# Row-max matmuls on the other half of the array, and the bf16 splits on GpSimd

## What was changed

Row-max chunk n takes the half 1 - n % 2 in place of n % 2 (its matmul and the place of its result both follow from this). The five steps of each split of queries and keys move, unchanged, from the queue of VectorE to that of GpSimd, at the same places of the list; GpSimd waits for the cleared operands, and VectorE waits, before it writes new queries or keys, for the split of the old.

```
--- before.py
+++ after.py
@@ -313,7 +313,7 @@
 
             lt, rest = divmod(n, A_PER_UNIT // LT)
             hh, rest = divmod(rest, 2 * FULL_CHUNKS)
-            return lt, hh, rest // 2, rest % 2
+            return lt, hh, rest // 2, 1 - rest % 2
 
         def slot(*item):
 
@@ -467,11 +467,35 @@
                                        zeros[:].rearrange("p t a h -> p (t a h)")[:, 0:2 * HD].rearrange("p (h d) -> p h d", d=HD)
                                        .unsqueeze(1).to_broadcast([P, ST, 2, HD]), ALU.add).then_inc(v_copied, 1)
 
-                for kind, batch, u, _ in FIRST + STEADY:
+                def split(batch, which, step):
+
+                    full, rest, aug, parts, done = (
+                        (q_f[:], q_rest, q_aug[:], Q_PART, q_split),
+                        (k_f[:].rearrange("p t n -> p (t n)"), k_rest, k_aug[:], K_PART, k_split))[which]
+
+                    def left(k):
+                        value = full if k == 0 else rest[:]
+                        return value.rearrange("p (h d) -> p h d", d=HD)
+
+                    k = step // 2
+                    part = block_of(aug, parts.index(k))
+                    if step:
+                        pool.wait_ge(done, 5 * batch + step)
+                    else:
+                        pool.wait_ge(prep_dve, PREP_DVE * batch + (1 + KV_ROUNDS if which else 1))
+                    if step % 2 == 0:
+                        pool.tensor_copy(part, left(k)).then_inc(done, 1)
+                    else:
+                        pool.tensor_tensor(left(k + 1), left(k), part, ALU.subtract).then_inc(done, 1)
+
+                pool.wait_ge(operands_clear, 4)
+                for kind, batch, u, n in FIRST + STEADY:
                     if kind == "turn":
                         split_maxima(batch, u)
                     elif kind == "v_copy":
                         copy_values(batch, u)
+                    elif kind == "split":
+                        split(batch, u, n)
 
                 spread, gather, heads, eighth, eps_col = selectors_in(held)
                 pool.wait_ge(prep_act, PREP_ACT * (B - 1) + CTX_ROUNDS)
@@ -776,27 +800,6 @@
                 dve.tensor_scalar(bq_row[:], bq_row[:], SCALE, None, ALU.mult).then_inc(bias_scaled, 1)
                 dve.wait_ge(bias_scaled, 1)
 
-                def split(batch, which, step):
-
-                    full, rest, aug, parts, done = (
-                        (q_f[:], q_rest, q_aug[:], Q_PART, q_split),
-                        (k_f[:].rearrange("p t n -> p (t n)"), k_rest, k_aug[:], K_PART, k_split))[which]
-
-                    def left(k):
-                        value = full if k == 0 else rest[:]
-                        return value.rearrange("p (h d) -> p h d", d=HD)
-
-                    k = step // 2
-                    part = block_of(aug, parts.index(k))
-                    if step:
-                        dve.wait_ge(done, 5 * batch + step)
-                    else:
-                        dve.wait_ge(prep_dve, PREP_DVE * batch + (1 + KV_ROUNDS if which else 1))
-                    if step % 2 == 0:
-                        dve.tensor_copy(part, left(k)).then_inc(done, 1)
-                    else:
-                        dve.tensor_tensor(left(k + 1), left(k), part, ALU.subtract).then_inc(done, 1)
-
                 def prep(batch, n):
                     what, i, who = PREP[n]
                     if who != "dve":
@@ -804,7 +807,9 @@
                     dve.wait_ge(prep_full, len(PREP) * batch + n + 1)
                     src = slot("prep", batch, 0, n)
                     if what == "q":
-
+                        if batch:
+
+                            dve.wait_ge(q_split, 5 * batch)
                         for lt in range(LT):
                             for half in range(2):
                                 def cols(ap, order):
@@ -821,6 +826,7 @@
                         if i == 0 and batch:
 
                             dve.wait_ge(v_copied, UNITS * batch)
+                            dve.wait_ge(k_split, 5 * batch)
                         tiles, r, w = min(4, ST - 4 * i), rows_of(4 * i), KVH * HD
                         both = src[0:r, 0:tiles * P].rearrange("p (t n) -> p t n", n=P)
                         bias = bkv_row[0:r, :].unsqueeze(1).to_broadcast([r, tiles, P])
@@ -875,8 +881,6 @@
                         normal(batch, u)
                     elif kind == "prep":
                         prep(batch, n)
-                    elif kind == "split":
-                        split(batch, u, n)
                     elif kind == "mask_any":
                         dve.wait_ge(mask_summed, B * LT)
                         dve.tensor_scalar(mask_any[:], mask_sum[:].rearrange("p b t -> p (b t)"), 0.0, None, ALU.not_equal).then_inc(mask_anyed, 1)
```

## What the kernel has to compute

```
q = hidden_state @ Wq + bq
k = encoder_hidden_state @ Wk + bk
v = encoder_hidden_state @ Wv + bv
...
scores = jnp.einsum('bkgld,bksd->bkgls', q, k) * scale
scores = scores + encoder_attention_mask[:, :, None, :, :]
attn = jax.nn.softmax(scores, axis=-1)
out = jnp.einsum('bkgls,bksd->bkgld', attn, v)
```

## Where the time went without the edit

| | |
|---|---|
| time, median of 3 runs | 973.54 us (972.22 to 975.16) |
| profiled execution, time | 974.65 us |
| its span | 972.9 us |
| PE busy | 858.3 us (88%) |
| DVE busy | 739.4 us (76%) |
| ACT busy | 567.0 us (58%) |
| POOL busy | 127.1 us (13%) |
| row-max reductions, DVE, 768 of 512 elements | 478.6 us busy, mean 683 ns |
| exponentials, ACT, 832 | 434.3 us busy, mean 600 ns |
| row-max matmuls, PE, 1024 | 253.7 us busy |
| score matmuls, PE, 832 | 244.4 us busy |
| value matmuls, PE, 1664 records | 224.9 us busy |

### One profiled run, no edit

How to read it: one execution, slowest core, us unless ns; L and a number is a source line. 1 busy time by engine, 2 the same in 40 slices (tenths; PEclk the granted TensorE clock), 3 DMA queues, 4 the chain that set the end, 5 groups by cost and what they waited for, 6 DMA issues and landing times. The chain is left out here.

```text
span 972.9 us, 13692 instructions
## 1 busy us (share of the span) xinstructions
PE 858.3 (88%) x5179; PEld 358.8 (37%) x5179; DVE 739.4 (76%) x1339; ACT 567.0 (58%) x1062; POOL 127.1 (13%) x179
## 2 busy tenths in 40 slices
PE   3399999999999899999989999999876989966878
PEld 3232333222324222222422222222134556745666
DVE  3498778798887978988788898999006877858656
ACT  3512866887885788788578887777862131110122
POOL 2100000000000000000000000000702533543100
PEclk9655999999999999999999999999997799988889
DMA  8702000011100002010000000000000000000001
GB/s 312 232 1 87 2 2 1 2 32 49 69 1 2 1 1 80 2 69 2 1 2 1 2 1 2 2 1 1 1 1 1 0 1 1 1 1 0 1 0 44
DMA packets 18027, 24.50 MB, mean 25 GB/s; under 512 B 2972, under 2 KB 16424, under 8 KB 17960
## 3 DMA queue, kind: packets, MB, share of 16 engines
q1 hardware_dynamic: 17528, 23.40, 7.1%
q10 hardware_dynamic: 432, 0.20, 0.1%
HBM read 22.35 MB, written 1.05 MB: 24 GB/s over the span
## 5 line engine op out<-in xcount | busy, mean ns | idle before, releaser
L841 DVE TENSOR_REDUCE max_part<-p_ring 128x1 f32<-128x512 f32 x768 | 478.6, 683 | 61.8 <-PE p_ring L593 53.3
L735 ACT ACTIVATE probs<-p_sc 128x512 f32<-128x512 f32 (+1 forms) x832 | 434.3, 600 | 123.2 <-PE p_sc L625 123.1
L593 PE MATMUL p_ring<-k_t,q_t 64*128 64x512 bf16 (+1 forms) x1024 | 253.7, 349 | 16.5 <-DVE max_part L841 10.2
L625 PE MATMUL p_sc<-q_t,k_t 64*128 64x512 bf16 (+1 forms) x832 | 244.4, 391 | 18.5 <-ACT probs L735 12.9
L645 PE MATMUL p_pv<-probs,v_aug 128*32 128x512 f32 (+1 forms) x1664 | 224.9, 613 | 0.1
L625 PEld LDWEIGHTS p_sc<-q_t,k_t 64*128 64x128 bf16 (+1 forms) x832 | 61.9, 94 | 298.1 <-ACT probs L735 229.2
L593 PEld LDWEIGHTS p_ring<-k_t,q_t 64*128 64x128 bf16 x1024 | 73.6, 98 | 86.2 <-DVE max_part L841 49.6
L453 POOL TENSOR_TENSOR max_split<-neg_max,zeros 128x16 bf16<-128x16 f32 x16 | 3.5, 220 | 506.7 <-DVE neg_max L851 506.7
L645 PEld LDWEIGHTS p_pv<-probs,v_aug 128*32 128x32 f32 (+1 forms) x1664 | 32.9, 108 | 59.9 <-ACT probs L735 48.5
L1473 DVE TENSOR_TENSOR_SCAN states<-w_all,states,kv_in 128x256 f32<-128x256 f32 x64 | 48.6, 831 | 0.3
L1115 PE MATMUL bank<-mixed,w_t 128*128 128x256 f32 x128 | 35.0, 423 | 7.4 <-issue 7.4
(11 more groups left out here) (172 smaller groups left out, 791.8 us busy)
## 6 DMA issues: line engine op xcount, KB each, us to landing
mask<-in_mask_Bx1xSxS_ff_dram SPq DMA_DIRECT2D x4, 1601.0 KB, 9.0
ctx_nat<-in_ctx_dram SPq DMA_DIRECT2D x4, 1536.0 KB
probs<-in_mask_Bx1xSxS_ff_dram SPq DMA_DIRECT2D x1, 1601.0 KB, 17.1
w_nat<-in_mask_Bx1xSxS_ff_dram SPq DMA_DIRECT2D x1, 1601.0 KB, 20.5
x_bat<-in_x_dram SPq DMA_DIRECT2D x4, 256.0 KB
x_nat<-in_x_dram SPq DMA_DIRECT2D x1, 1024.0 KB
out_dram<-o_nat SPq DMA_DIRECT2D x4, 256.0 KB, 2.1
q_t<-max_t SPq DMA_DIRECT2D x32, 6.0 KB
```

The lines of the kernel that those rows point to most:

```text
L593: mm = pe.matmul(out[:, at:at + s1 - s0], q_t[rows, u, h, lt * P:(lt + 1) * P], k_t[rows, u, s0:s1], start=True, stop=not masked)
L625: mm = pe.matmul(out, k_t[rows, u, t * P:t * P + r], q_t[rows, u, heads, :], start=True, stop=not masked)
L735: act.activation(probs[0:r, t_buf(u, t), score_tile(j), :], p_sc[0:r, e % SCORE_BUFFERS, :], ACT.Exp).then_inc(exp_done, 1)
L841: ins = dve.tensor_reduce(max_part[:, lt, half, hh, k:k + 1], sc, AX.X, ALU.max)
```

## On the chip

The edit saved 4.8% of the run time.

| | before | after |
|---|---|---|
| time, median | 973.03 us (972.22 to 975.16, 4 runs) | 926.74 us (924.99 to 928.78, 4 runs) |
| ratio, after to before | | 0.9522, 95% interval 0.9496 to 0.9547 |
| span of the profiled execution | 972.9 us | 927.0 us |
| PE busy | 858.3 us | 786.1 us |
| DVE busy | 739.4 us | 709.3 us |

The kernel became 46.3 us faster. I placed the gain by the instant at which VectorE starts the last reduction of the maxima of each unit (the one into `neg_max`). The first of these came at 78.99 us before and 79.52 after, the sixteenth at 681.32 and 634.42; so the 15 units between take 602.33 us before and 554.90 after, 47.43 less. What follows the sixteenth takes 291.6 us before and 292.6 after and gains nothing.

A forecast was written before the change was run, and what follows sets the result against it. The prediction took TensorE's 2.60 us group rhythm in the attention part as the bound, with VectorE the next limit. It summed 973.5 - 27 (groups) - 4 (splits) + 5 (start) to about 947 us, range 930 to 966.

The forecast's parts named there:

- A group goes from 2.60 to 2.39 us: Attention: row-max matmul on the other half starts beside the fourth score matmul, about 0.22 us earlier; group takes 2.39 us.
- VectorE leaves only 0.12 to 0.18 us a group: Attention: VectorE, 2.42 us a group, becomes next limit; 195 groups give 23 to 35 us, taken as 27.
- The splits return 4 us: Attention: splits cost VectorE some 6.5 us a batch, partly stalling row-max matmuls; perhaps 4 us over three batches return.
- The start comes 5 us later: Start: slower GpSimd splits, 10.5 us on keys behind 6.5 on queries, delay the key transposes at 35.60 about 5 us.
- The danger on the other side: No group gain, start 5 us later, split of maxima queued 2 us each batch: about 984 us; slower 0.10.

## Afterwards

### Why the prediction was right in direction and too small

The main cause of the 46.3 us: in each group of four score matmuls, four row-max matmuls and the value matmuls, the last row-max matmul stood behind the fourth score matmul on the same half of the array. That score matmul waits for the first exponential of its group to free a bank, so the row-max matmul came 0.23 us after it, and the value matmuls, which need both halves, 0.53 us after it. On the other half it starts at once, and the values start 0.32 us after the score matmul. A group shrinks from 2.60 to 2.39 us. With the halves changed alone the kernel took 938.55 us, 34.8 less than before; with only the row-max matmuls of the last two positions changed 940.42; with only those of the first two 972.65, no gain; and with every half as before but the last row-max matmul issued ahead of the fourth score matmul 941.37. The move of the splits alone gave 10.5 us (962.84).

Point by point:

- A group goes from 2.60 to 2.39 us: right; successive value matmuls of plain groups lie 2.39 to 2.40 us apart.
- VectorE leaves only 0.12 to 0.18 us a group, and disturbance takes part of that, so 27 us: this is the first term that was mis-sized (the 0.12 has no figure behind it). The cap set VectorE's 2.42 us for four full reductions against the 2.60 us of the fastest groups. But VectorE lags and catches up over the ring, so that means count: a plain unit took 34.70 us before, 2.67 for each of its 13 groups, and VectorE was busy for 31.39 us of it after, 2.41 a group (four of the 52 reductions are short, 0.42 us each in place of 0.68). So 0.25 us a group was free, more than the 0.205 that TensorE gave back: the unit went to 32.04 us. Most groups with preparation gained as well. The halves gave 34.8 us alone, and 36.1 us beside the moved splits (from 962.84 to 926.74 us).
- The splits return 4 us: too small. Their steps take VectorE 6.5 us a batch, 19.6 over the three batches that are prepared beside the attention, as was taken; but of these about half came back and not a fifth. Moved alone they gave 10.0 us over the 15 units. The three units that hold the query split and the start of the key split went from 47.60 to 45.20 us each, 7.2 together. VectorE's split steps fell between reductions that TensorE's ring of four banks was waiting for; behind one such step, a cast of 0.58 us, TensorE stood 0.70 us, and with them in place the three groups around the query split took 12.98 us whatever half the row maxima had.
- The start comes 5 us later: this step failed altogether. The first row-max matmul came at 47.01 us instead of 46.48, and the key transposes at 36.51 instead of 35.60, in an execution that was already 0.90 us later when VectorE began to write the queries (22.93 instead of 22.03). Three errors made the 5 us. A step of 832 elements took 0.88 or 1.77 us on GpSimd, not 2.1: three of the five steps are casts, which take half of a subtraction's time, and the price had come from an operation of two tensors. The split of the keys did not stand behind that of the queries either: that one ended at 28.41 us, and GpSimd then stood 0.88 us until VectorE had written the keys. And the wait that ended last was not the one for the splits: the transposes wait for all five steps and for ScalarE's copies of the parts; the copies need only the first three steps, and the last copy ended later than the fifth step.

The rows of both kernels for that last point are these two, of before and of after (transposes of the keys, and the idle time ahead of them with what ended it):

```profile
35.60 1.49 PE L572 MATMUL p_ring<-ident_b,k_aug 128*128 128x128 bf16 x13 [6.80 <-ACT k_aug L707]
```

```profile
36.51 1.50 PE L596 MATMUL p_ring<-ident_b,k_aug 128*128 128x128 bf16 x13 [6.80 <-ACT k_aug L731]
```

TensorE stood 6.80 us in both, and ScalarE ended it in both. The copies began at 33.01 us before and 33.91 after, right behind a sum over a mask that stands ahead of them in ScalarE's queue, though the third step was done by 31.25 and 32.95. All of the slower split on GpSimd went into that shadow: it ended at 35.73 us, ahead of the end of ScalarE's last copy at 36.36.

- The danger on the other side, a split of the maxima that queues 2 us behind the splits of the keys: the queue is there, and costs nothing. After, the maxima of a unit were ready at 465.07 us and GpSimd took them up at 467.04, behind a cast of keys that ran to 467.08. But TensorE comes to the transposes of the split maxima only 3.95 us after the maxima, as in the units without such a queue (3.77 to 4.62 us), and GpSimd had finished 3.4 us after them. Before, the transposes came 5.83 us after the maxima (497.86 to 503.69), since VectorE's split steps held TensorE: with the splits alone moved it is 4.61 us, with the halves alone changed still 5.83. The row of before names VectorE for part of that, and the two rows of GpSimd after show the queue:

```profile
503.69 0.28 PE L610 MATMUL p_ring<-ident_b,max_split 128*24 128x128 bf16 x2 [0.71 <-DVE max_part L841]
```

```profile
466.20 0.88 POOL L487 CAST k_aug<-k_rest 128x832 bf16<-128x832 f32 x1
467.04 0.22 POOL L453 TENSOR_TENSOR max_split<-neg_max,zeros 128x16 bf16<-128x16 f32 x1
```

Together: 27 us should have been about 35, and -4 + 5, a loss of 1 us, should have been a gain of 10.5. The second is the larger part of the 20 us by which the sum missed (11.5 us, against 8 for the halves); the last microsecond is what both changes give more together than one by one. That the two gains do not simply add in a stretch is seen in the three groups around the query split: 0 us from the halves alone, 1.09 from the splits alone, 1.36 from both.

A part of these gains comes by the granted clock. The unit behind a query split mostly has one stretch of 3.41 us in which the granted clock is 0.50, the lower of the two levels (1.2 GHz), where it is else 1.00. This is one of before, behind waits of TensorE for VectorE of 0.34, 0.21, 0.71 and 0.21 us (stretch: its length, then busy us and count of PE, PEld, DVE, ACT, POOL, then clock, DMA share, GB/s):

```profile
505.07:508.48 3.41, 3.41 (x20) 0.83 (x17) 0.96 (x2) 3.41 (x6) 0.00 (x0) 0.50 0.01 4
```

In it eight value matmuls took 1.94 us in place of 1.07. Such a unit of before took 40.97 us where the stretch began 7 us into it and 42.13 where it began 12.8 us into it. With the splits alone moved two of the three units have the stretch (41.1 and 41.0 us) and one has not (39.85); after, two have it (38.78 and 38.59) and one has not (37.44). So the 10.0 us of the splits are 7.2 in the three units of the query split, all at clock 1.00, and 2.8 in which the clock has a part. In the first unit the clock rose to 1.00 at 98.88 us before and at 90.73 after, and that unit lost 4.46 us where a plain one lost 2.66; that the other 1.8 us are the clock's is likely and not shown. The plain units are at 1.00 in both kernels. Why the stretch is missing in one unit and not in its sisters stays open.

### What to carry to other kernels

Where matmuls fill half the array, read the order of work for each half, not for the engine: find the matmul that waits for another engine, and put nothing on its half behind it that a full-array matmul needs next; another half or an earlier place in the order did equally well here (34.8 and 34.0 us). Set the limit of the next engine against a gain by means over a whole period, not by the fastest stretch of each. And a small job between the reductions of an engine that feeds a short ring costs time even though that engine is idle for a quarter of the span: about half of the jobs' 19.6 us came back here. On an idle engine, where it took 1.5 to 1.7 times as long, it cost nothing, as its results were not the last thing waited for.

### What the runs showed of the hardware

Matmuls on different halves are not only concurrent; by the records they pass each other. In the kernel before, the order of issue is score 1 and row max 1 (both lower half), score 2 and row max 2 (both upper half). In its timeline the two score matmuls (x2) together occupy 0.39 us from 401.35 on, the time of one; so score 2 started with score 1. The two row-max matmuls between and behind them started only then, together, by this row of the same timeline:

```profile
401.57 0.38 PE L593 MATMUL p_ring<-k_t,q_t 64*128 64x512 bf16 x2
```

So row max 1, issued ahead of score 2, started 0.22 us after it. The Trainium skill, TensorEngine Tiling (Array Packing), section Key Properties, says that tiles operate independently, and the trace agrees: score 2 started beside score 1 and 0.22 us ahead of row max 1, which was issued before it. The Trainium skill, TensorE: Matmul & The Clock Gate, section The mechanism, calls matmuls "strict FIFO, no reordering"; the records of this kernel show otherwise for matmuls on different halves, and here the measurement decides. It also fits that row-max matmuls on the other half at the first two positions bought nothing (972.65 us): each half had its four matmuls to do either way.
